# Laying out anew the order of every engine's work within a pass of a software-pipelined decoder layer

## The chip, the cores and the metric

The kernel runs on one core of a Trainium2 chip. The metric is the device time in microseconds (us) of one execution. PE is TensorE (PEld its weight loads), DVE is VectorE, ACT is ScalarE, POOL is GpSimd, SP is SyncE, which in this kernel issues all DMA transfers (its queue is SPq in the rows).

## The reference, cut to what matters

```python
x = x + attn(layernorm(x))            # 16 heads; softmax over the QUERY axis: softmax(scores, axis=2)
x = x + xattn(layernorm(x), ctx)      # 16 heads; band mask |i-j| <= 64, softmax over keys
h = layernorm(x)                      # router: softmax over 8 experts, top 2, weights renormalised
x = x + ((h @ W[e] + p[e]) * w[e]).sum(top 2)
# x, ctx: (32, 128, 256) float32; all weights 256 x 256 (experts 8 x 256 x 256)
```

The self attention reshapes the projected rows directly to (heads, tokens, 16), so that its "heads" are groups of 8 rows; that is why its operands are laid out by transfers.

## The kernel before, in words

The 32 batches are 16 groups of two. Each group goes through five stages: PROJECT (layer norm 1, q1, k1, v1), SELF (self attention, o1), CROSS (layer norm 2, q2, k2, v2, cross attention), ROUTE (o2, layer norm 3, router), EXPERTS. Pass i of the program works on stage PROJECT of group i, SELF of group i-1, and so on to EXPERTS of group i-4. So there are 20 passes; passes 0 to 3 and 16 to 19 have fewer stages, passes 4 to 15 have all five. (Pass 0 begins at 0 us, pass 1 at 39.8, pass 2 at 65.1, pass 4 at 142.8, pass 10 at 421.9, pass 16 at 701.6.) The passes 5 to 15 are a loop on each engine.

Every product in high precision is three matmul groups: each operand is split into a rounded high part (ACT: `high_*`, a copy that rounds) and a low rest (DVE: `low_*`, a subtraction). In the lists below, a call is a piece of one stage:

- PE: `experts_half(0..15)` (three 512-column matmuls each, two halves fill the bank f0 to f7), `turn_*` (four transposes), `project_*` (six matmuls a part), `self_scores(u)`, `self_weights(u)`, `cross_scores(u)`, `cross_turn(u)`, `cross_attend(u)` for the eight units u of two heads, `route` (the logits).
- ACT: `self_exps(u)` and `cross_exps(u)` (four exponentials of 128x128 each), `scale_second(q)` and on DVE `sum_first(q)` (the experts' outputs, of the second and of the first batch), `copy_turned(even u)`, `spread_r`, `copy_r`, `base`.
- DVE: `self_max(u)`, `cross_max(u)` (four masked reductions), `self_invert(u)`, `copy_turned(odd u)`, `route` (about 22 small dependent instructions), `normalize1..3`, `add_x1`, `add_x2` (each with the layer norm's statistics), `copy_w_row`, `lay_k1` (a copy of 128x2048), `divide_o2`.
- POOL: `deviation1..3` (a sum and a power for a layer norm), `sum_second` (eight adds), `weigh_v`, `residual1/2`; in pass 0 also `clear_operands` (memsets of five tiles) and `clear_v2`.
- SP: `lay_k2`, `lay_q2`, `lay_k1`, `lay_q1` (six transfers each, from 128 partitions to every fourth row of the attention's operands), `spread_w`, `load_context`, `load_x`, `store`.

Each engine takes its list strictly in order, in every pass the same one, and calls wait on semaphores for each other. What does not take part in a pass is skipped. PSUM has seven banks that are handed round by hand: `BANK_USERS` is PE's order of first writes with the stage and the bank of each, and `freed_before(i, name)` makes a writer wait until the bank's previous user has been read. The space for exponentials has three places, so `self_exps(u)` waits for `self_weights(u-3)` and `cross_exps(u)` for `cross_turn(u-3)`.

Of the kernel before, what the change touches and what calls it, by code (L numbers as in the profile page):

```python
# [36 lines left out]


BANK_USERS = [
    ("f0", EXPERTS, 4), ("turn_ctx", CROSS, 1), ("f1", EXPERTS, 3), ("f2", EXPERTS, 6), ("f3", EXPERTS, 2),  # L40
    ("s0", SELF, 5), ("s1", SELF, 0), ("f4", EXPERTS, 3), ("f5", EXPERTS, 1), ("turn_h2", CROSS, 4),
    ("f6", EXPERTS, 2), ("f7", EXPERTS, 4), ("o2", ROUTE, 6), ("k2", CROSS, 3), ("s2", SELF, 4),
    ("q2", CROSS, 2), ("s3", SELF, 5), ("s4", SELF, 3), ("s5", SELF, 1), ("v2", CROSS, 0),
    ("turn_h3", ROUTE, 4), ("s6", SELF, 6), ("turn_h1", PROJECT, 5), ("logits", ROUTE, 2), ("s7", SELF, 4),
    ("k1", PROJECT, 0), ("q1", PROJECT, 6), ("c0", CROSS, 3), ("c1", CROSS, 5), ("c2", CROSS, 4),
    ("t0", CROSS, 1), ("c3", CROSS, 0), ("c4", CROSS, 2), ("t1", CROSS, 3), ("v1", PROJECT, 1),
    ("t2", CROSS, 5), ("c5", CROSS, 4), ("attended", CROSS, 6), ("c6", CROSS, 0), ("t3", CROSS, 3),
    ("turn_o1", SELF, 2), ("t4", CROSS, 5), ("c7", CROSS, 1), ("t5", CROSS, 3), ("o1", SELF, 4),
    ("t6", CROSS, 2), ("t7", CROSS, 1), ("turn_r", CROSS, 2),
]  # L50


def decoder_layer(nc, x, ctx, wq1, bq1, wk1, bk1, wv1, bv1, wo1, bo1,
# [71 lines left out]
    with stack:  # L125
# [208 lines left out]
        def _(sp):  # L334
# [43 lines left out]
            def iteration(i):  # L378
# [54 lines left out]
                lay_k1()  # L433
                lay_q1()
                load_x()
# [11 lines left out]
        def _(pool):  # L447
# [105 lines left out]
            pipeline(pool, iteration)  # L553

# [2 lines left out]
        def _(act):  # L557
# [41 lines left out]
            def iteration(i):  # L599
# [165 lines left out]
                cross_exps(3)  # L765
                cross_exps(4)
                copy_turned(2)
                cross_exps(5)
                high_o1()
                cross_exps(6)  # L770
                copy_turned(4)
# [10 lines left out]
        def _(dve):  # L782
# [58 lines left out]
            def iteration(i):  # L841
# [270 lines left out]
                sum_first(3)  # L1112
                add_x2()
                self_invert(0)
                self_max(2)
                self_invert(1)
                low_k2()
                normalize3()
                self_max(3)
# [3 lines left out]
                normalize1()
                split_first()
                self_max(5)
                low_h3()
                self_invert(3)
                self_max(6)
                add_v2()
                self_invert(4)  # L1130
                low_h1()
                router_max()
                self_max(7)
                self_invert(5)
                route()
                cross_max(0)
                self_invert(6)
                self_invert(7)
                cross_max(1)
                copy_w_row()  # L1140
                low_k1()
                cross_max(2)
                cross_max(3)
                cross_max(4)
                low_q1()
                copy_turned(1)
                cross_max(5)
                cross_max(6)
                add_v1()
                copy_turned(3)  # L1150
                low_o1()
                cross_max(7)
                copy_turned(5)
                split_later()
                lay_k1()
                invert_r()
                copy_turned(7)
                add_x1()
                divide_o2()
                normalize2()  # L1160

# [4 lines left out]
        def _(pe):  # L1166
# [38 lines left out]
            def iteration(i):  # L1205
# [190 lines left out]


                experts_half(0)
                experts_half(1)
                turn_ctx()  # L1400
                experts_half(2)
                experts_half(3)
                experts_half(4)
                experts_half(5)
                experts_half(6)
                self_scores(0)
                experts_half(7)
                self_scores(1)
                experts_half(8)
                experts_half(9)  # L1410
                experts_half(10)
                turn_h2()
                experts_half(11)
                experts_half(12)
                experts_half(13)
                experts_half(14)
                project_out2(0)
                experts_half(15)
                project_out2(1)
                project_k2(0)  # L1420
                project_k2(1)
                self_scores(2)
                project_q2(0)
                project_q2(1)
                self_weights(0)
                self_scores(3)
                self_scores(4)
                self_scores(5)
                project_v2(0)
                self_weights(1)  # L1430
                turn_h3()
                self_weights(2)
                self_scores(6)
                project_v2(1)
                turn_h1()
                route()
                self_scores(7)
                self_weights(3)
                self_weights(4)
# [31 lines left out]
                cross_attend(4)
                cross_attend(5)
# [32 lines left out]
```

How the kernel before makes its waits and increments, by code:

```python
    def wait(eng, sem, value):  # L113
        if not isinstance(value, int) or value > 0:
            eng.wait_ge(sem, value)
# [1 line left out]
    def wait_alone(eng, sem, value):  # L118
        if not isinstance(value, int) or value > 0:
            eng.wait_ge(sem, value)
            eng.sem_inc(passed[eng.engine], 1)
# [210 lines left out]
        @block.sync  # L333
# [13 lines left out]
                for r in range(2):  # L347
                    to = (r + b) % 2
                    sp.dma_start(o2_raw[b][to * P // 2:(to + 1) * P // 2], o2_rows[r]).then_inc(later_weights_in, 16)
            for n in names[FIRST_WEIGHTS:7]:
                sp.dma_start(w_raw[n], w_dram[n].rearrange("(c p) n -> p c n", p=P)).then_inc(later_weights_in, 16)
            sp.dma_start(router_raw, router).then_inc(router_in, 16)
            for k in range(2 * C):
                c, some = k // 2, slice(k % 2 * EX // 2, (k % 2 + 1) * EX // 2)
                sp.dma_start(e_raw[k].rearrange("p (e n) -> p e n", n=D),
                             experts[some, c * P:(c + 1) * P, :].rearrange("e p n -> p e n")).then_inc(experts_in, 16)
            sp.wait_ge(zeros_ready, 4)
            def lay_part(n, split, target, j, part):
# [72 lines left out]
                lay_k1()  # L433
                lay_q1()
                load_x()
            for i in range(FIRST):
                iteration(i)
            with sp.Fori(FIRST, LAST - 1) as i:
                iteration(i)
            for i in range(LAST - 1, NG + STAGES - 1):
                iteration(i)
            sp.wait_ge(stored, 16 * NG)
```

## Time and profile before

| | before |
|---|---|
| median of 3 runs | 834.68 us (833.36 to 835.04) |
| profiled execution: time, span | 833.52 us, 831.7 us |
| busy: PE, DVE, ACT, POOL | 715.3, 666.6, 603.3, 210.8 us |
| passes 4 to 15, all stages | 142.8 us to 701.6 us, 46.57 us each |
| chain that ended last, by engine | PE 58%, DVE 19%, ACT 12%, issue 7% |

The span is that of the instructions; the profiled execution's own time is 1.8 us longer. No single engine fills a pass; which one decides changes within it, so the order of the lists is what is to be read.

### The profile page before, as it was taken

Reading aid. Unit: us, or ns where it says so; the run is one execution under the profiler, and the core shown is the slowest. Engines: PE = TensorE matmul, PEld = TensorE weight load, DVE = VectorE, ACT = ScalarE, POOL = GpSimd, SP = SyncE. Lnnn points to the kernel's source line nnn. Section 1 sums busy time; section 2 is a strip of 40 time slices with the busy share of each in tenths; the row PEclk is TensorE's granted clock in tenths of the full one; section 3 lists DMA queues with packets and bytes.
Section 4 is the critical chain, followed back from the end, with each engine's and each line's share of the span. In section 5 each row is a group of like instructions: output and inputs, shape, how many; then the busy total and the mean of one; then the engine's idle time right before and its main releaser. Section 6 shows DMA issues by size and latency. Waiting matters only on the chain.

```text
span 831.7 us, 21096 instructions
## 1 busy us (share of the span) xinstructions
PE 715.3 (86%) x5954; PEld 587.8 (71%) x5954; DVE 666.6 (80%) x2519; ACT 603.3 (73%) x2610; POOL 210.8 (25%) x296
## 2 busy tenths in 40 slices
PE   0367888989898998989898999989898999988677
PEld 0346676868677786868787777878687777767456
DVE  7757788897978888897979788897979788776643
ACT  2465878696969788796969778786969788783632
POOL 7001112314131232314131232314131232214032
PEclk9778999999999999999999999999999999989598
DMA  7514332231423332231423333231413333201100
GB/s 190 163 35 137 87 103 78 78 110 39 113 73 89 101 88 79 84 103 40 112 63 89 101 88 91 81 95 47 112 56 89 101 88 90 72 19 46 45 13 13
DMA packets 79337, 68.68 MB, mean 83 GB/s; under 512 B 12984, under 2 KB 79296, under 8 KB 79296
## 3 DMA queue, kind: packets, MB, share of 16 engines
q1 hardware_dynamic: 79296, 68.20, 29.4%
q8 instruction: 18, 0.29, 0.1%
q14 instruction: 23, 0.19, 0.1%
HBM read 13.38 MB, written 4.19 MB: 21 GB/s over the span
## 4 chain that ended last, share of the span: by engine, by line
PE 58%; DVE 19%; ACT 12%; issue 7%; POOL 2%; SPq 1%; DMA 1%; DVEq 0%; POOLq 0%; ACTq 0%
PE bank L1324 21%; ACT space L589 10%; PE bank L1198 9%; PE bank L1271 6%; PE bank L1186 5%; PE bank L1287 4%; PE bank L1176 4%; PE bank L1227 3%; PE bank L1259 3%; DVE bank L880 2%; DVE nmax L827 2%; DVE h L821 1%; PE small L1245 1%; DVE q_split L803 1%; DVE space L889 1%
## 5 line engine op out<-in xcount | busy, mean ns | idle before, releaser
L589 ACT ACTIVATE space<-bank,nmax 128x128 f32<-128x128 f32 x1024 | 367.6, 416 | 41.9 <-DVE nmax L880 23.8
L589 ACT ACTIVATION_READ_ACCUMULATOR space<-bank,nmax 128x1 f32 x1024 | 258.7, 255 | 0.0
L1324 PE MATMUL bank<-w_experts,turned_h 128*128 128x512 f32 x768 | 199.0, 403 | 0.0
L1324 PEld LDWEIGHTS bank<-w_experts,turned_h 128*128 128x128 f32 x768 | 140.2, 191 | 27.8
L880 DVE CUSTOM_DVE_ANT_0 bank<-bank,mask 128x128 f32<-128x128 f32 x512 | 131.8, 324 | 13.3 <-PE bank L1259 12.2
L661 ACT ACTIVATE space<-bank,r_c 128x256 f32<-128x256 f32 x128 | 55.1, 472 | 85.8 <-PE bank L1324 71.4
L515 POOL TENSOR_TENSOR space<-space 128x256 f32<-128x256 f32 x128 | 95.0, 742 | 75.9 <-ACT space L661 61.4
L1271 PE MATMUL bank<-ident,space 128*128 128x128 f32 x512 | 86.9, 302 | 14.6 <-ACT space L589 14.6
L827 DVE TENSOR_REDUCE nmax<-bank 128x4 f32<-128x512 f32 x128 | 85.5, 679 | 10.9 <-PE bank L1227 10.9
L536 POOL TENSOR_TENSOR o<-v,w_tok 128x512 f32<-128x512 f32 x16 | 17.0, 1060 | 288.6 <-DMA w_tok<-w_row 288.6
L1271 PEld LDWEIGHTS bank<-ident,space 128*128 128x128 f32 x512 | 60.7, 151 | 32.0 <-ACT space L589 21.9
L1245 PE MATMUL small<-space,rsum 128*32 128x128 f32 x1024 | 49.6, 290 | 27.6 <-DVE rsum L871 27.5
L880 DVE DVE_READ_ACCUMULATOR2_ANT nmax<- 128x1 f32 x512 | 72.5, 142 | 0.0
L902 DVE SCALAR_TENSOR_TENSOR space<-bank,r_c,space 128x256 f32<-128x256 f32 x128 | 61.8, 483 | 12.3 <-PE bank L1324 7.3
L1227 PE MATMUL bank<-qs,ks 128*128 128x256 f32 x256 | 56.9, 331 | 12.8 <-issue 11.4
L1259 PE MATMUL bank<-ks,qs 128*128 128x256 f32 x256 | 58.1, 335 | 7.0 <-DMA qs<-q_split 6.1
L1198 PE MATMUL bank<-w_v,turned_in 128*128 128x256 f32 x384 | 61.8, 299 | 0.0
L1186 PE MATMUL bank<-turned_in,w_k 128*128 128x256 f32 x384 | 55.0, 294 | 4.6 <-DVE turned_in L795 4.5
L1198 PE MATMUL bank<-w_o,turned_o 128*128 128x256 f32 x384 | 57.5, 294 | 1.5 <-DVE turned_o L795 1.4
L1198 PEld LDWEIGHTS bank<-w_o,turned_o 128*128 128x128 f32 x384 | 53.3, 197 | 5.5 <-DVE turned_o L795 2.1
L1227 PEld LDWEIGHTS bank<-qs,ks 128*128 128x128 f32 x256 | 41.1, 199 | 22.3 <-issue 18.2
L1186 PEld LDWEIGHTS bank<-turned_in,w_k 128*128 128x128 f32 x384 | 50.2, 198 | 8.7 <-DVE w_v L788 4.5
(116 smaller groups left out, 1214.2 us busy)
## 6 DMA issues: line engine op xcount, KB each, us to landing
qs<-q_split SPq DMA_DIRECT2D x192, 128.0 KB, 2.4
ks_in<-k_split SPq DMA_DIRECT2D x96, 128.0 KB, 2.4
ks<-k_split SPq DMA_DIRECT2D x96, 128.0 KB, 2.4
x_in<-in_x SPq DMA_DIRECT2D x16, 256.0 KB, 2.7
c_in<-in_ctx SPq DMA_DIRECT2D x16, 256.0 KB, 3.0
out<-space SPq DMA_DIRECT2D x16, 256.0 KB, 2.2
space<-in_L_ffn_expert_weights SPq DMA_DIRECT2D x3, 512.0 KB, 7.2
w_tok<-w_row SPq DMA_DIRECT2D x64, 4.0 KB
```

The costliest lines, as they stand in the source:

```text
L515: nc.gpsimd.tensor_tensor(y[:, 1, :], y[:, 1, :], scaled[:, e % 4, :], ALU.add)\
L589: last = nc.scalar.activation(e[:, u % SLOTS, hh, b, :], scores[:, col:col + P], ACT.Exp, bias=nmax[:, u, hh * PAIR + b:hh * PAIR + b + 1] ...
L827: nc.vector.tensor_reduce(nmax[:, u, :], scores.rearrange("p (s a) -> p s a", a=P), AX.X, ALU.max, negate=True).then_inc(maxed, 1)
L880: last = nc.vector.tensor_tensor_reduce(block, block, mask[:], 1.0, MASKED, ALU.add, ALU.min, nmax2[:, u, s:s + 1])
L902: nc.vector.scalar_tensor_tensor(out=y[:, 0, :], in0=bank[:, bank_of(f"f{2 * q}"), (e % 2) * D:(e % 2 + 1) * D], scalar=r_c[:, 0, e:e + 1] ...
L1186: last = nc.tensor.matmul(bank[:, bank_of(name), m * TOK2:(m + 1) * TOK2], weights[:, wp, c, m * P:(m + 1) * P], turned[:, xp, c, :], star ...
L1198: last = nc.tensor.matmul(bank[:, bank_of(name), b * D:(b + 1) * D], turned[:, xp, c, b * TOK:(b + 1) * TOK], weights[:, wp, b, c, :] if l ...
L1227: last = nc.tensor.matmul(bank[:, bank_of(f"s{u}"), hh * TOK2:(hh + 1) * TOK2], ks1[:, e, :], qs1[:, :, :, t:t + 8], start=True, stop=True)
L1245: last = nc.tensor.matmul(w_sum[tile:tile + BLOCK, :], rsum1[:, at:at + BLOCK], e1[:, u % SLOTS, hh, b, :], start=(u == 0), stop=(u == UNI ...
L1259: last = nc.tensor.matmul(bank[:, bank_of(f"c{u}"), hh * TOK2:(hh + 1) * TOK2], qs2[:, e, :], ks2[:, :, e, :], start=True, stop=True)
L1271: last = nc.tensor.transpose(bank[:, bank_of(f"t{u}"), col:col + P], e2[:, u % SLOTS, hh, b, :], ident[:])
L1324: last = nc.tensor.matmul(bank[:, bank_of(f"f{f}"), :], turned_h3[:, xp, c, b * TOK:(b + 1) * TOK], WE[:, wp, c, col:col + 2 * D], start=( ...
```

## The change

The lists of all five engines and the bank table are written in another order. The calls, their instructions and the number of transfers are the same; the router's chain on DVE (`route`) stays one piece. Below, the changed parts; calls that keep their place are left out.

```diff
 # SP
-load_context()
 lay_k2()
 lay_q2()
+load_context()
+spread_w()
 store()
-spread_w()
 # POOL
 deviation1()
-clear_operands()
+deviation3()
 sum_second()
-deviation3()
 weigh_v()
 residual2()
 residual1()
+deviation2()
+clear_operands()
 clear_v2()
-deviation2()
 # ACT
 high_ctx()
 high_o2()
 scale_second(0)
-scale_second(1)
 self_exps(0)
 high_h2()
-scale_second(2)
-scale_second(3)
 self_exps(1)
 high_k2()
+scale_second(1)
 self_exps(2)
+scale_second(2)
 high_q2()
+high_h3()
+scale_second(3)
 self_exps(3)
-high_h3()
+high_h1()
 self_exps(4)
-high_h1()
+router_exps()
 self_exps(5)
-router_exps()
...
 copy_turned(6)
 spread_r()
+base()
 copy_r()
-base()
 # DVE
+self_max(0)
 sum_first(0)
 low_o2()
-self_max(0)
 low_ctx()
+sum_first(1)
 self_max(1)
 statistics1()
 low_h2()
-sum_first(1)
-sum_first(2)
-sum_first(3)
+self_max(2)
 add_x2()
 self_invert(0)
+sum_first(2)
+self_max(3)
 low_k2()
 normalize3()
+self_invert(1)
+sum_first(3)
+normalize1()
...
 copy_turned(5)
-split_later()
-lay_k1()
+add_x1()
 invert_r()
 copy_turned(7)
-add_x1()
+split_later()
+lay_k1()
 divide_o2()
 normalize2()
```

PE's new list, in full (E is `experts_half`, S `self_scores`, W `self_weights`, c `cross_scores`, t `cross_turn`, a `cross_attend`):

```
E0 turn_ctx S0 E1 E2 E3 E4 E5 S1 E6 S2 turn_h2 E7 out2(0,1) k2(0,1) E8 E9 E10 S3 E11 q2(0) E12 S4
E13 E14 q2(1) E15 turn_h3 S5 v2(0) W0 W1 v2(1) turn_h1 S6 route S7 W2 W3 k1(0,1) W4 q1(0,1) c0 c1
W5 W6 W7 c2 v1(0) t0 c3 v1(1) c4 t1 a0 t2 c5 a1 turn_o1 t3 a2 c6 t4 c7 out1(0) a3 t5 out1(1) a4 a5
t6 t7 a6 a7 turn_r
```

The rest of DVE's new list, from `normalize1` on: self_max(4), low_q2, low_h3, self_max(5), self_invert(2), add_v2, self_max(6), self_invert(3), low_h1, router_max, self_max(7), self_invert(4), route, self_invert(5), self_invert(6), cross_max(0), self_invert(7), cross_max(1), split_first (pass 0 only), copy_w_row, low_q1, cross_max(2), cross_max(3), copy_turned(1), low_k1, cross_max(4), cross_max(5), add_v1, copy_turned(3), low_o1, cross_max(6), cross_max(7), copy_turned(5), and then as in the diff. In the bank table, the experts' eight results now use banks 4, 2, 1, 2, 1, 4, 3, 6 (before 4, 3, 6, 2, 3, 1, 2, 4).

## Rows read from the trace of the kernel before

**Rows 1.** Windows of passes 10, 17, 18: length, busy PE PEld DVE ACT POOL, clock, DMA share, GB/s.

```profile
421.90:468.30 46.40, 42.89 (x375) 35.11 (x374) 39.81 (x157) 36.86 (x162) 12.17 (x17) 1.00 0.31 85
...
747.10:791.70 44.60, 34.93 (x240) 28.22 (x237) 29.24 (x124) 23.45 (x92) 9.22 (x13) 0.81 0.15 42
791.70:813.70 22.00, 16.59 (x80) 13.79 (x77) 8.28 (x18) 5.95 (x13) 6.82 (x10) 0.86 0.04 13
```

**Rows 2.** Timeline of PE, pass 10: start, us, engine, line, instructions [idle before].

```profile
421.90 1.65 PE L1324 MATMUL bank<-w_experts,turned_h 128*128 128x512 f32 x6
...
441.77 0.66 PE L1176 MATMUL bank<-ident,h 128*128 128x128 f32 x4
442.72 0.43 PE L1245 MATMUL small<-space,rsum 128*32 128x128 f32 x8 [0.29 <-DVE rsum L871]
443.08 0.53 PE L1227 MATMUL bank<-qs,ks 128*128 128x256 f32 x2
...
444.16 0.60 PE L1176 MATMUL bank<-ident,h 128*128 128x128 f32 x4
```

**Rows 3.** Timeline of DVE, passes 10 and (last row) 11.

```profile
424.91 0.73 DVE L821 TENSOR_SCALAR h<-x,moments,rstd 128x256 f32<-128x256 f32 x2 [1.40 <-POOL rstd L469]
...
447.42 0.17 DVE L930 RECIPROCAL r_rsum<-r_sum 128x2 f32<-128x2 f32 x1 [0.18 <-ACT r_exp L678]
...
451.60 0.30 DVE L880 CUSTOM_DVE_ANT_0 bank<-bank,mask 128x128 f32<-128x128 f32 x1
...
464.90 1.22 DVE L1099 CAST ks<-ks_in 128x2048 fp32r<-128x2048 f32 x1
...
466.81 0.69 DVE L889 COPY space<-bank 128x512 f32<-128x512 f32 x1 [0.44 <-PE bank L1271]
467.42 0.68 DVE L1067 TENSOR_TENSOR x<-bank,x_o 128x512 f32<-128x512 f32 x1
...
469.24 0.69 DVE L1091 TENSOR_TENSOR o<-bank,o 128x512 f32<-128x512 f32 x1
```

**Rows 4.** Timeline of ACT, pass 10.

```profile
446.66 0.29 ACT L678 ACTIVATE r_exp<-bank,r_nmax 128x8 f32<-128x8 f32 x1
...
452.74 0.37 ACT L589 ACTIVATE space<-bank,nmax 128x128 f32<-128x128 f32 x1 [1.18 <-DVE nmax L880]
```

**Rows 5.** Timelines of DVE, POOL and PE in passes 0 and 1.

```profile
5.99 10.65 DVE L821 TENSOR_SCALAR h<-x_in,moments,rstd 128x256 f32<-128x256 f32 x2 [1.26 <-POOL rstd L469]
...
5.90 1.80 POOL L528 MEMSET ks_in<- 128x2048 f32 x1
...
17.51 1.26 POOL L472 TENSOR_TENSOR x_o<-x_in,brow 128x512 f32<-128x512 f32 x1
...
39.79 1.62 PE L1227 MATMUL bank<-qs,ks 128*128 128x256 f32 x6 [11.39 <-issue]
```

**Rows 6.** Transfers of passes 0 and 10: issues, time to landing, a step of the chain.

```profile
9.54 0.43 SPq L344 DMA_DIRECT2D brow<-in_L_xattn_bo  x1
...
25.92 3.83 SPq L364 DMA_DIRECT2D ks_in<-k_split  x6
...
brow<-in_L_xattn_bo SPq DMA_DIRECT2D x1, 128.0 KB, 4.9
...
33.02 2.43 DMA qs<-q_split
...
461.22 3.75 SPq L364 DMA_DIRECT2D qs<-q_split  x6
```

**Rows 7.** The chain that ended last, passes 10 and 17.

```profile
423.99 3.50 PE bank L1324 x15
...
434.10 0.71 PE bank L1198 x6
...
764.35 1.68 DVE h L821 x2
```

**Rows 8.** Timeline of PE, pass 18.

```profile
808.51 1.11 PE L1176 MATMUL bank<-ident,h 128*128 128x128 f32 x4 [3.94 <-DVE h L821]
```

More of the change, by code:

```diff
@@ L39 @@
 BANK_USERS = [
[L40 to L49, printed above, removed]
+    ("f0", EXPERTS, 4), ("turn_ctx", CROSS, 5), ("s0", SELF, 0), ("f1", EXPERTS, 2), ("f2", EXPERTS, 1),
+    ("s1", SELF, 6), ("f3", EXPERTS, 2), ("s2", SELF, 3), ("turn_h2", CROSS, 4), ("o2", ROUTE, 1),
+    ("k2", CROSS, 5), ("f4", EXPERTS, 1), ("f5", EXPERTS, 4), ("s3", SELF, 0), ("q2", CROSS, 1),
+    ("f6", EXPERTS, 3), ("s4", SELF, 4), ("f7", EXPERTS, 6), ("turn_h3", ROUTE, 3), ("s5", SELF, 2),
+    ("v2", CROSS, 5), ("turn_h1", PROJECT, 3), ("s6", SELF, 6), ("logits", ROUTE, 1), ("s7", SELF, 5),
+    ("k1", PROJECT, 0), ("q1", PROJECT, 2), ("c0", CROSS, 6), ("c1", CROSS, 1), ("c2", CROSS, 3),
+    ("v1", PROJECT, 4), ("t0", CROSS, 6), ("c3", CROSS, 2), ("c4", CROSS, 1), ("t1", CROSS, 5),
+    ("attended", CROSS, 3), ("t2", CROSS, 0), ("c5", CROSS, 6), ("turn_o1", SELF, 5), ("t3", CROSS, 0),
+    ("c6", CROSS, 1), ("t4", CROSS, 2), ("c7", CROSS, 5), ("o1", SELF, 0), ("t5", CROSS, 4), ("t6", CROSS, 6),
+    ("t7", CROSS, 0), ("turn_r", CROSS, 2),
 ]
@@ L765, in iteration @@
                 cross_exps(3)
+                copy_turned(2)
                 cross_exps(4)
-                copy_turned(2)
+                high_o1()
                 cross_exps(5)
-                high_o1()
+                copy_turned(4)
                 cross_exps(6)
-                copy_turned(4)
                 cross_exps(7)
@@ L1109, in iteration @@
                 low_h2()
[L1110 to L1112 removed]
+                self_max(2)
                 add_x2()
                 self_invert(0)
[L1115 to L1116 removed]
+                sum_first(2)
+                self_max(3)
                 low_k2()
                 normalize3()
[L1119 removed]
+                self_invert(1)
+                sum_first(3)
+                normalize1()
                 self_max(4)
                 low_q2()
+                low_h3()
+                self_max(5)
                 self_invert(2)
[L1123 to L1126, printed above, removed]
+                add_v2()
+                self_max(6)
                 self_invert(3)
[L1128 to L1130 removed]
                 low_h1()
@@ L1133, in iteration @@
                 self_max(7)
+                self_invert(4)
+                route()
                 self_invert(5)
-                route()
+                self_invert(6)
                 cross_max(0)
-                self_invert(6)
                 self_invert(7)
                 cross_max(1)
+                split_first()
                 copy_w_row()
-                low_k1()
+                low_q1()
                 cross_max(2)
                 cross_max(3)
+                copy_turned(1)
+                low_k1()
                 cross_max(4)
-                low_q1()
-                copy_turned(1)
                 cross_max(5)
-                cross_max(6)
                 add_v1()
@@ L1151, in iteration @@
                 low_o1()
+                cross_max(6)
                 cross_max(7)
                 copy_turned(5)
+                add_x1()
+                invert_r()
+                copy_turned(7)
                 split_later()
                 lay_k1()
-                invert_r()
-                copy_turned(7)
-                add_x1()
                 divide_o2()
@@ L1398, in iteration @@
                 experts_half(0)
+                turn_ctx()
+                self_scores(0)
                 experts_half(1)
-                turn_ctx()
                 experts_half(2)
@@ L1404, in iteration @@
                 experts_half(5)
+                self_scores(1)
                 experts_half(6)
-                self_scores(0)
+                self_scores(2)
+                turn_h2()
                 experts_half(7)
-                self_scores(1)
+                project_out2(0)
+                project_out2(1)
+                project_k2(0)
+                project_k2(1)
                 experts_half(8)
@@ L1411, in iteration @@
                 experts_half(10)
-                turn_h2()
+                self_scores(3)
                 experts_half(11)
+                project_q2(0)
                 experts_half(12)
+                self_scores(4)
                 experts_half(13)
                 experts_half(14)
-                project_out2(0)
+                project_q2(1)
                 experts_half(15)
[L1419 to L1427, printed above, removed]
+                turn_h3()
                 self_scores(5)
                 project_v2(0)
+                self_weights(0)
                 self_weights(1)
-                turn_h3()
-                self_weights(2)
-                self_scores(6)
                 project_v2(1)
                 turn_h1()
+                self_scores(6)
                 route()
                 self_scores(7)
+                self_weights(2)
                 self_weights(3)
-                self_weights(4)
                 project_k1(0)
                 project_k1(1)
+                self_weights(4)
                 project_q1(0)
@@ L1449, in iteration @@
                 cross_scores(2)
+                project_v1(0)
                 cross_turn(0)
                 cross_scores(3)
+                project_v1(1)
                 cross_scores(4)
                 cross_turn(1)
-                project_v1(0)
+                cross_attend(0)
                 cross_turn(2)
                 cross_scores(5)
-                cross_attend(0)
-                project_v1(1)
+                cross_attend(1)
+                turn_o1()
+                cross_turn(3)
+                cross_attend(2)
                 cross_scores(6)
-                cross_turn(3)
-                turn_o1()
-                cross_attend(1)
                 cross_turn(4)
-                turn_router()
                 cross_scores(7)
-                cross_attend(2)
+                project_out1(0)
                 cross_attend(3)
                 cross_turn(5)
-                project_out1(0)
                 project_out1(1)
```

3 lines of the change are left out of this document (2 added, 1 removed).

## The prediction

> **What bounds the kernel now.** I read the windows of whole passes first. In pass 10 PE is busy 42.9 us of 46.4, DVE 39.8, ACT 36.9 [rows 1]: no engine is full, so the order decides. The passes 4 to 15 repeat this within 0.3 us; 12 x 46.57 us are 559 of the 832 us. Then I read the timelines of PE, DVE and ACT through pass 10 beside the chain of waits, and found three parts.
>
> First, from 421.9 to about 441.8 PE runs almost without a gap; DVE and ACT follow it. Then the lists get in each other's way: `self_weights(2)` starts 0.95 us after `turn_h3` did, a turn that takes about 0.44, as its inverted sums stand behind `low_q2` on DVE; `turn_h1` starts at 444.16 and the router's chain on DVE at 447.42 [rows 2, 3]. Second, that chain holds DVE to 451.60, 4.2 us; ACT stands 1.18 us at its end, before the first cross exponential at 452.74 [rows 3, 4]. Third, from 451.60 DVE works nearly without a gap up to the last `copy_turned`, which ends at 467.42, and PE's last `cross_attend` and `turn_r` hang on that: the next pass begins 0.9 us later, at 468.3 [rows 1, 3]. So the pass is: time to the router's chain (25.5), the chain (4.2), DVE's rest (15.8), PE's tail (0.9).
>
> **The change part by part, all five stages.** Nothing is added, so every term is a wait that goes or comes.
>
> *Up to the router.* PE's new list has before `turn_h1` what the old one has, less `self_scores(6)` and `self_weights(2)` (0.36 us each), and without the stall of 0.95 - 0.44 = 0.5 [rows 2]. `turn_h1` then starts at 22.26 - 0.72 - 0.5 = 21.0 us into the pass. For this PE may wait nowhere earlier. I followed the banks: E6 needs `scale_second(0)` (ready about 4.5, PE there at 5.2), E8 needs `add_x2`'s first instruction (9.65 against 10.2), project_q2 needs `sum_first(2)` (12.7 against 13.2), E12 needs the third exponentials (13.3 against 14.0), S4 needs `scale_second(2)` (14.2 against 14.7). All hold, by 0.4 to 0.7 us. From `turn_h1` to the router's chain it was 3.26 us. Now ACT has only one exponential unit (1.4 us) between `high_h1` and the router's, PE one S before the logits, DVE one maximum before the chain; link by link this gives 3.1 to 3.3, so I keep 3.26. The chain starts at 24.3 instead of 25.5, 1.2 us earlier.
>
> *The router's chain*: unchanged, 4.2 us, ends at 28.5. ACT has by then done its self exponentials and q1, k1 at about 29.3 to 29.6, just as the first cross maxima come; so ACT is second in line there and no further gain is to be had.
>
> *After it.* DVE's work up to `copy_turned(7)` was 15.82 us less 0.86 idle (0.44 of it at the end) = 14.96. The 128x2048 copy of `lay_k1` (1.13 from start to start) goes behind it, `add_x1` with its statistics (467.42 to 469.24, 1.82) comes before it: 15.65 [rows 3]. 28.5 + 15.65 + 0.9 = 45.0. I saw few waits of DVE in the new order (t1, t3, t5, c5 and o1 each come 0.1 to 1.1 us ahead of it), and allow 0.3 for those that just miss: **45.3 us a pass**, 1.27 less.
>
> *What pays for the new order of the tail.* `normalize2` waited 1.40 us for POOL [rows 3]; with `add_x1` four calls earlier POOL's 2.3 us are covered, and that puts the next pass's first maxima early enough for S0 ahead of E1. `base` now runs in the gap while PE turns r, and `copy_r` after it. Cover that is given up: S0 comes 1.1 us into the pass, before it was 5.4. It needs q1 laid: SP issued these six by 461.22 + 3.75 = 464.97, 2.4 us to landing, 467.4 [rows 6]. In the new pass they start after `lay_k1` again, with `spread_w` and `store` ahead, and land about 44.0, where S0 stands at 46.4. Behind that waits all of PE. `load_context` and `store` moved on SP cost 0.4 us each and nobody waits.
>
> *POOL.* `deviation3` now stands before `sum_second`, so the eight adds (0.87 us each) start about 11.8 and run to about 21, over `normalize3` and `normalize1`, which before met POOL idle. What that costs is seen once: in pass 17 such a pair took 1.68 instead of 0.73 us under POOL's add [rows 3, 7]. At most 0.95 each, on DVE; behind the two there are about 1.0 and 0.55 us in which DVE waits for E13 and for project_v2. I put nothing beyond the 0.3 above. The Trainium skill (SBUF — State Buffer, "two separate sides") says that the pair of ports is locked for a whole instruction and the other engine blocks: by that rule a pair waits up to one add for each of its two instructions, 1.5 us, and the row of pass 17 agrees in kind.
>
> Twelve passes give 15.2 us.
>
> **Pass 0.** The first normalize took 10.65 us instead of 0.7, from 5.99 to 16.64, exactly while POOL cleared the operands (from 5.90) [rows 5]. With `clear_operands` behind `residual1` that is free, and the weights' splits on DVE with it. But POOL now first waits for the bias rows: 9.54 + 4.9 = 14.4, then 1.26 for x_o1; the four memsets that SP waits for took 10.5 and end at 26.2. SP starts laying at 26.3 instead of 25.92; the last q1 transfer goes 7.1 later and lands in 2.43: 35.8 [rows 5, 6]. The other path, the weights' splits and the copy of k1 on DVE, comes to about 33.5 from the same rows' spans. Self attention starts at 35.8 instead of 39.79: **-4.0**. Bounds: if the splits are slowed by the memsets as the normalize was, nothing is won; if SP's wait is hidden, 5.5. The same page says that DVE work with two SBUF inputs is blocked only by POOL work that reads SBUF, and memsets don't; no row here shows it.
>
> **The short passes.** Passes 2 and 3 have the same wait for POOL before `normalize2`: -0.75 each, -1.5. Pass 16: -1.0, from the router's start alone. Pass 17: its chain ran through o2, `normalize3` (ended 766.03, 18.9 into the pass) and `turn_h3`. Now o2 is eight halves earlier and `turn_h3` waits for PE alone: 16 x 0.70 + 6 x 0.71 + 2 x 0.44 = 16.3, **-2.5** [rows 7]. Pass 18: `turn_h3` was at 808.51, 16.8 in, after an idle 3.94; now 16 x 0.70 + 2 x 0.71 + 0.9 at E8, which waits for `add_x2`, = 13.5: -3.3 [rows 7, 8]. Pass 19: f1 and f3 share bank 2, so E6 waits for `scale_second(0)`, behind the router's chain and `base`: +0.8; a shorter gap before the logits gives back 0.6. Together **-3.1**.
>
> **Sum.** 15.2 + 4.0 + 1.5 + 1.0 + 2.5 + 3.1 = 27.3. 833.5 - 27.3 = 806.2; the median lies 1.2 above the profiled execution: 807.4.
>
> **The rivals.**
> - *The tail's chain is looser* (0.15). DVE, ACT and PE hand each other t0 to t7, and several hand-overs hold by only 0.1 to 0.2 us (t1 before `copy_turned(1)`, `low_k1` before t2, `cross_max(4)` and (6) before ACT). Against it: these are pitches measured start to start. If each of five misses by 0.2, a pass is 46.3: 12 x 1.0 back, 819.
> - *DVE is starved by POOL* (0.12). In pass 0 normalize's first instruction waited through several memsets on end, not one [rows 5]. If `normalize3` waits until `sum_second` pauses (about 17.0), the router slips 1.1 us: 46.4 a pass, 820. Against it: the adds wait for each other by semaphore, memsets don't.
> - *S0 is too early* (0.06), the one on the other side. If q1 lands after 46.4, all of PE waits behind S0, in 15 passes. From 2.4 us later than I reckon it costs its full lateness; to lose the whole gain it must be 2.4 + 27.3 / 15 = 4.2 us late. At 5 us late: 833.5 + 12 = 847. Only a late `w_laid` can do it, since SP has `spread_w` in front of both lays.
> - *No change* (0.04): the bound is DVE's load, 39.8 of 46.4, and what is won before the router is lost behind it: only the ends remain, minus what the tail costs, 830 to 836.
>
> **How the numbers follow.** Forecast 0.58: 807.4, its own range 800 to 815 (45.3 +- 0.5 a pass, pass 0 between 0 and -5.5). The first two rivals reach 820; I end the range at 823. Not more than 0.1 lies above, some 0.08 below 798. A measurement of this kernel tells about 0.2% from nothing. Faster 0.87, same 0.04, slower 0.09.
>
> **What would show it.** Right: passes of 45.0 to 45.6 us; the router's chain starts 24.3 us in; PE without idle up to `turn_h1`; the first `h` of pass 0 under 1 us; first self scores near 36; `turn_h3` of pass 18 at 13.5 in. Wrong: a row of PE's idle before S0 (transfer), before c5, t2 or c6 (tail), `h` instructions of over 1 us in each pass with POOL's adds beside them, or split instructions of pass 0 of several us.

## The result, and the profile after

The changed kernel takes 806.7 us (median of 4 runs, 805.5 to 807.34), the kernel before 834.23 in the same session: a ratio of 0.967, 95% interval 0.965 to 0.969. The prediction said 807.4 and faster. The profiled execution took 806.43 us with a span of 804.7 (831.7 before), so the spans differ by 27.0 us; the steps of the prediction sum to 27.3.

First the page of the changed kernel: busy time, and the engines on the chain that ended last.

```profile
PE 696.5 (87%) x5954; PEld 573.2 (71%) x5954; DVE 669.5 (83%) x2519; ACT 603.2 (75%) x2610; POOL 223.3 (28%) x296
...
PE 53%; ACT 18%; DVE 16%; issue 7%; SPq 3%; POOL 2%; DMA 1%; ACTq 0%; DVEq 0%; POOLq 0%
```

DVE and ACT work as long as before (666.6 and 603.3 us). PE's 715.3 us became 696.5 for the same 5954 matmuls: busy time also grows with slow stretches, and from 138 to 700 us the mean granted clock was 0.98 before and is 1.00 now (windows of both traces). On the chain ACT has risen from 12% to 18% and PE fallen from 58% to 53%. Now the windows of passes 10, 17, 18 and 19, columns as in [rows 1].

```profile
410.06:455.33 45.27, 42.06 (x375) 34.91 (x374) 40.80 (x157) 36.84 (x163) 13.15 (x18) 1.00 0.32 87
...
726.50:768.00 41.50, 32.49 (x240) 26.21 (x238) 27.98 (x120) 23.29 (x93) 8.00 (x11) 0.88 0.16 46
768.00:785.60 17.60, 15.34 (x78) 12.50 (x77) 8.90 (x18) 5.20 (x11) 6.74 (x10) 0.98 0.00 1
785.60:804.70 19.10, 14.25 (x49) 10.88 (x49) 7.53 (x31) 4.76 (x14) 5.87 (x8) 0.77 0.08 27
```

Pass 10 holds the same instructions on PE (375 matmuls in both) in 45.27 instead of 46.40 us; over passes 4 to 15 the mean is 45.29, before 46.57. Where inside the pass it comes from is seen in the timelines of PE and DVE.

```profile
410.06 0.95 PE L1324 MATMUL bank<-w_experts,turned_h 128*128 128x512 f32 x3
...
430.73 0.60 PE L1176 MATMUL bank<-ident,h 128*128 128x128 f32 x4
...
444.33 0.43 PE L1287 MATMUL bank<-space,v 128*32 128x128 f32 x8 [1.01 <-ACT space L589]
...
433.99 0.17 DVE L930 RECIPROCAL r_rsum<-r_sum 128x2 f32<-128x2 f32 x1
...
438.17 0.30 DVE L880 CUSTOM_DVE_ANT_0 bank<-bank,mask 128x128 f32<-128x128 f32 x1
...
454.43 1.40 DVE L1099 CAST ks<-ks_in 128x2048 fp32r<-128x2048 f32 x1
```

`turn_h1` starts 20.67 us into the pass (22.26 in [rows 2]), the router's chain 23.93 us in (25.5 in [rows 3]), the first cross maximum 28.1, and the next E0 (455.33) 0.90 us after `copy_turned(7)` has given way to the cast. In the window up to `turn_h1` PE is busy all 20.67 us.

```profile
410.06:430.73 20.67, 20.67 (x139) 18.08 (x138) 18.04 (x42) 12.85 (x47) 8.56 (x14) 1.00 0.22 61
```

The start: timelines of DVE, POOL, SP and PE in pass 0.

```profile
5.92 0.74 DVE L821 TENSOR_SCALAR h<-x_in,moments,rstd 128x256 f32<-128x256 f32 x2 [1.26 <-POOL rstd L469]
...
13.93 1.28 POOL L472 TENSOR_TENSOR x_o<-x_in,brow 128x512 f32<-128x512 f32 x1 [8.05 <-DMA brow<-in_L_xattn_bo]
15.15 1.80 POOL L528 MEMSET ks_in<- 128x2048 f32 x1
16.89 5.26 POOL L528 MEMSET qs<- 128x4096 f32 x2
...
21.83 1.11 DVE L788 SCALAR_TENSOR_TENSOR w_q<-space,w_q 128x256 fp32r<-128x256 f32 x2
...
25.73 3.83 SPq L364 DMA_DIRECT2D ks_in<-k_split  x6
...
35.34 1.65 PE L1227 MATMUL bank<-qs,ks 128*128 128x256 f32 x6 [15.34 <-DMA qs<-q_split]
```

The first `h` takes 0.74 us instead of 10.65 [rows 5]. SP lays at almost the old moment [rows 6], and the first self scores start at 35.34, 4.45 us earlier. They wait for the last transfer of q1 now. In the kernel before they started at 39.79, right behind the copy of k1, which stood behind the late splits of the weights (timeline of DVE in the kernel before):

```profile
38.47 1.22 DVE L1099 CAST ks<-ks_in 128x2048 fp32r<-128x2048 f32 x1
```

### The profile page after: what moved, and what is told of

Same layout as the page of the kernel before. It is cut to its first block, busy times and chain, and to the rows that moved or that the text cites. A ratio compares the mean times of both kernels' runs of the same rounds, so it can differ in the third digit from the quotient of the medians.

```text
span 804.7 us, 21107 instructions
## 1 busy us (share of the span) xinstructions
PE 696.5 (87%) x5954; PEld 573.2 (71%) x5954; DVE 669.5 (83%) x2519; ACT 603.2 (75%) x2610; POOL 223.3 (28%) x296
## 4 chain that ended last, share of the span: by engine, by line
PE 53%; ACT 18%; DVE 16%; issue 7%; SPq 3%; POOL 2%; DMA 1%; ACTq 0%; DVEq 0%; POOLq 0%
PE bank L1324 23%; ACT space L589 15%; PE bank L1198 8%; PE bank L1186 5%; PE bank L1271 4%; PE bank L1176 4%; PE bank L1259 3%; DVE bank L880 2%; PE bank L1227 2%; DVE space L889 2%; SPq L364 2%; DVE stats L810 2%; PE bank L1287 2%; DVE x L1067 1%; DVE turned_o L795 1%
## 5 line engine op out<-in xcount | busy, mean ns | idle before, releaser
L589 ACT ACTIVATION_READ_ACCUMULATOR space<-bank,nmax 128x1 f32 x1024 | 255.7, 253 | 0.0
L1324 PE MATMUL bank<-w_experts,turned_h 128*128 128x512 f32 x768 | 205.1, 403 | 0.8 <-DVE x L978 0.8
L1271 PE MATMUL bank<-ident,space 128*128 128x128 f32 x512 | 81.5, 285 | 9.6 <-ACT space L589 4.8
L902 DVE SCALAR_TENSOR_TENSOR space<-bank,r_c,space 128x256 f32<-128x256 f32 x128 | 61.8, 483 | 30.8 <-PE bank L1324 27.3
L1227 PE MATMUL bank<-qs,ks 128*128 128x256 f32 x256 | 61.8, 333 | 20.6 <-DMA qs<-q_split 15.3
L1271 PEld LDWEIGHTS bank<-ident,space 128*128 128x128 f32 x512 | 57.2, 143 | 25.8 <-issue 13.3
L467 POOL TENSOR_SCALAR rstd<-moments 128x2 f32<-128x2 f32 x48 | 25.1, 524 | 180.8 <-DVE moments L814 180.8
L1287 PE MATMUL bank<-space,v 128*32 128x128 f32 x1024 | 51.6, 284 | 24.9 <-ACT space L589 11.1
L580 ACT ACTIVATE q_split<-bank,bcol 128x256 fp32r<-128x256 f32 x64 | 28.0, 510 | 49.7 <-PE bank L1186 49.7
L1227 PEld LDWEIGHTS bank<-qs,ks 128*128 128x128 f32 x256 | 44.4, 202 | 26.7 <-DMA qs<-q_split 15.4
L1198 PE MATMUL bank<-w_v,turned_in 128*128 128x256 f32 x384 | 57.5, 286 | 0.0
```

Source lines behind the costliest of these rows:

```text
L589: last = nc.scalar.activation(e[:, u % SLOTS, hh, b, :], scores[:, col:col + P], ACT.Exp, bias=nmax[:, u, hh * PAIR + b:hh * PAIR + b + 1] ...
L902: nc.vector.scalar_tensor_tensor(out=y[:, 0, :], in0=bank[:, bank_of(f"f{2 * q}"), (e % 2) * D:(e % 2 + 1) * D], scalar=r_c[:, 0, e:e + 1] ...
L1198: last = nc.tensor.matmul(bank[:, bank_of(name), b * D:(b + 1) * D], turned[:, xp, c, b * TOK:(b + 1) * TOK], weights[:, wp, b, c, :] if l ...
L1227: last = nc.tensor.matmul(bank[:, bank_of(f"s{u}"), hh * TOK2:(hh + 1) * TOK2], ks1[:, e, :], qs1[:, :, :, t:t + 8], start=True, stop=True)
L1271: last = nc.tensor.transpose(bank[:, bank_of(f"t{u}"), col:col + P], e2[:, u % SLOTS, hh, b, :], ident[:])
L1287: last = nc.tensor.matmul(attended[tile:tile + 2 * HD, col:col + P], v2_by_head[:, b, e, :], e2_t[:, u % 2, hh, b, :], start=(u % 2 == 0), ...
```

## The experiments

A pass below is the mean of passes 4 to 15. Each run stood beside runs of the kernel before on the same chip; ratios are to those.

**The memsets' place, undone and alone.** `clear_back` puts `clear_operands` back, `clear_alone` moves it in the kernel before.

```diff
 deviation1()
+clear_operands()      # clear_back, in the changed kernel
 ...
 residual1()
 deviation2()
-clear_operands()
```

> The changed kernel with POOL's clear_operands back in its old place, right after deviation1; nothing else. If the start's gain is the normalize of pass 0 no longer standing under POOL's memsets, that normalize takes some 10 us again, the first self scores come near 39.8 us, and the time is 4.4 us above the changed kernel: 811. Rival: the earlier first scores come from the other moves in pass 0 (q1 before k1 on ACT and DVE, add_x1, the SP list): then 807.

> The kernel before with only clear_operands moved, to behind residual1. Same theory: 4 to 4.4 us below the kernel before, 830; first self scores near 35.5 us, passes of 46.6 us as before. Rival: 834. If the splits of the weights were slowed by the memsets as the normalize was, the first scores would stay near 39.8 too.

Measured: `clear_back` 813.21 us, ratio 0.975 (0.973 to 0.977), pass 45.29; `clear_alone` 829.21 us, ratio 0.993 (0.992 to 0.995), pass 46.53. Moved alone the call is worth 3.9 us by the spans (831.7 to 827.8) and 5.1 by the medians (834.31 to 829.21). `clear_alone` has its first self scores at 35.26, as expected. Undone in the changed kernel the move costs 6.5 us (813.2 against 806.7), 2 us more than the start had gained, and the first self scores come at 43.26, where 39.8 was expected. The timelines of DVE and POOL in `clear_back` say why.

```profile
6.01 12.68 DVE L821 TENSOR_SCALAR h<-x_in,moments,rstd 128x256 f32<-128x256 f32 x2 [1.25 <-POOL rstd L469]
...
5.93 1.80 POOL L528 MEMSET ks_in<- 128x2048 f32 x1
7.67 5.25 POOL L528 MEMSET qs<- 128x4096 f32 x2
12.87 3.51 POOL L528 MEMSET ks<- 128x4096 f32 x1
16.32 0.96 POOL L528 MEMSET rsum<- 128x1040 f32 x1
17.25 1.29 POOL L472 TENSOR_TENSOR x_o<-x_in,brow 128x512 f32<-128x512 f32 x1
```

The normalize pair starts at 6.01 and ends at 18.69, just after the last of six POOL instructions that follow each other without a pause (18.54). Its first instruction takes 11.41 us, until the fifth of them has ended, and the second waits for the sixth, `residual1` (17.25), which now joins the row. So DVE is held 2 us longer than in [rows 5]. About 1.5 us more come from the new order of DVE: `low_h1` stands before the first splits of the weights, and the split of w_q starts at 21.27 instead of 17.67. Passes 1 to 3 give 1.8 us back.

In the kernel before DVE got in sooner, after three memsets and after one more (timelines of DVE and POOL in the kernel before):

```profile
12.97 3.67 DVE L821 TENSOR_SCALAR h<-x_in,moments,rstd 128x256 f32<-128x256 f32 x1
...
12.84 3.65 POOL L528 MEMSET ks<- 128x4096 f32 x1
```

This is the second instruction of the pair. It waits for one memset, and that memset takes 3.65 us, in `clear_back` 3.51. The Trainium skill (SBUF — State Buffer, "Who interferes with whom") says that a `tensor_scalar` can run in a mode that uses the pair of ports which DVE shares with GpSimd, and that whoever issues first has the pair for its whole instruction while the other is blocked; the trace agrees, and adds that a waiting DVE can be passed over between POOL instructions that follow closely, three memsets long in one kernel and five in the other. What decides when it gets in is not shown. The same page says that DVE work with two SBUF inputs contends with POOL work that reads SBUF, not with POOL work that only writes. The splits of the weights show both: in the changed kernel a pair takes 1.08 us at 10.82 with POOL idle and 1.11 at 21.83 beside memsets, in the kernel before it takes 1.98 at 17.67 beside `residual1`, which reads two tiles.

**The two halves of the new order.** `first_new` has the new lists of all engines up to the router and the old ones behind; `second_new` the reverse. The bank table of each half goes with its half, and the memsets' new place is in both.

```diff
# first_new: PE, lists of the changed kernel up to c0, then of the kernel before
 E0 turn_ctx S0 E1 ... turn_h1 S6 route S7 W2 W3 k1(0,1) W4 q1(0,1)
-c0 c1 W5 W6 W7 c2 v1(0) t0 c3 v1(1) c4 t1 a0 t2 c5 ...
+c0 c1 W5 W6 W7 c2 t0 c3 c4 t1 v1(0) t2 c5 a0 v1(1) ...
```

> The new order up to the router's chain on each engine, the old order behind it (banks handed round to suit; POOL all new; clear_operands late). My theory: the pass gains where the router's chain starts 1.3 us earlier, but without the new tail normalize2 waits 1.4 us for POOL again, DVE's first maxima and add_x2 come later, and E8 waits about 0.75 us for add_x2. A pass of 46.0 us, in all 834 - 12 x 0.55 - 4.4 for the start - 3 to 5 for the last passes = 819. Rival (the gain belongs to the tail): passes of 46.5 us, 829.

> The old order up to the router's chain, the new one behind it (banks handed round to suit; deviation3 behind sum_second as before; clear_operands late). My theory: DVE's rest takes its 15.7 us from wherever the router's chain ends, and that ends where it did: passes of 46.5 to 46.8 us, only the start's 4.4 us are won, 829 to 831. Rival (the gain belongs to the tail): passes of 45.5 us, 816.

Measured: `first_new` 810.06 us, ratio 0.971 (0.969 to 0.972), pass 45.73, `turn_h1` 21.42 us in and 24.27 from there to the next E0. `second_new` 832.32 us, ratio 0.9975 (0.9965 to 0.9984), pass 46.74, `turn_h1` 22.24 in, 24.47 behind. The first half gave more than expected (819 us with passes of 46.0), the second less (829 to 831). So the first half alone gives 0.84 us a pass, the second alone costs 0.17, and together they give 1.28. The second half is no gain of its own: from `turn_h1` on, the changed kernel needs 24.60 us against 24.14 (444.16 to 468.30) in [rows 1, 2]. It pays by what it does for the next pass. With the old tail DVE waits for POOL in front of `normalize2` and PE then waits at E8 (timelines of DVE and PE in `first_new`):

```profile
414.89 0.74 DVE L821 TENSOR_SCALAR h<-x,moments,rstd 128x256 f32<-128x256 f32 x2 [1.40 <-POOL rstd L469]
...
422.73 2.37 PE L1324 MATMUL bank<-w_experts,turned_h 128*128 128x512 f32 x9 [0.30 <-DVE x L978]
```

Without these waits `turn_h1` is 0.75 us earlier, 0.3 of which the tail takes back. What the bank table or the list of a single engine is worth no run shows.

**`turn_h1` late.** `h1_late` is the changed kernel with S6 and W2 ahead of `turn_h1` again, as in the kernel before.

```diff
 project_v2(1)
-turn_h1()
+self_weights(2)
 self_scores(6)
+turn_h1()
 route()
 self_scores(7)
-self_weights(2)
```

> The changed kernel with self_scores(6) and self_weights(2) ahead of turn_h1 on PE again, two pieces of 0.36 us; the other lists as they are. If the path runs through turn_h1, route and the router's chain on DVE, each pass is 0.7 us longer: 12 x 0.7 and some in passes 3 and 16, 8 to 10 us above the changed kernel, 815 to 817. Rival: the router's chain has slack in the new order and DVE's or ACT's load sets the pass: below 2 us more, 807 to 809.

Measured: 820.42 us, ratio 0.984 (0.983 to 0.985), pass 46.10, 0.81 more than after. `turn_h1` is at 21.49 us in, 0.82 later, and the router's chain at 24.74. What `turn_h1` loses, the pass loses. The run does not single out the router's chain, though: ACT now waits 0.78 us in front of `high_h1`, and the chain that ended last goes from `turn_h1` through ACT's exponentials to 448.5, where the router's chain on DVE ends as well. Pass 1 became 2.95 us longer besides, which is most of why the total was beyond the expectation.

**The cast ahead of the last `copy_turned`.** `lay_early` keeps `add_x1` early but has `split_later` and `lay_k1` before `invert_r` and `copy_turned(7)`, where they stood before.

```diff
 add_x1()
-invert_r()
-copy_turned(7)
 split_later()
 lay_k1()
+invert_r()
+copy_turned(7)
```

> The changed kernel with DVE's lay_k1 (the copy of 128x2048) ahead of invert_r and copy_turned(7), not behind. If DVE's work up to copy_turned(7) sets the end of the pass, the pass is 1.1 us longer, 820; if the copy also blocks behind POOL's residual1, which runs at that time, up to 2.2 us longer, 833. Rival: PE's own tail (turns, attends, out1) sets the end and the copy is hidden: 807.

Measured: 860.92 us, ratio 1.033 (1.030 to 1.036), pass 49.31: 4.0 us more than after, where 1.1 to 2.2 were expected. The timelines of DVE, POOL and PE show two reasons, and a window behind them a third.

```profile
433.26 2.13 DVE L1099 CAST ks<-ks_in 128x2048 fp32r<-128x2048 f32 x1
...
433.05 1.26 POOL L472 TENSOR_TENSOR x_o<-x_in,brow 128x512 f32<-128x512 f32 x1 [6.56 <-DVE stats L810]
...
436.26 0.47 PE L1287 MATMUL bank<-space,v 128*32 128x128 f32 x8 [2.60 <-DVE space L889]
...
437.43 1.63 PE L1324 MATMUL bank<-w_experts,turned_h 128*128 128x512 f32 x3
...
436.30:440.00 3.70, 3.70 (x21) 3.06 (x22) 1.34 (x3) 1.47 (x5) 0.00 (x0) 0.54 0.12 43
```

The cast, 1.22 us alone [rows 3], takes 2.13 because `x_o` of POOL started 0.21 us ahead of it. PE stands 2.60 us for `copy_turned(7)`. After that idle the granted clock is 0.54, close to the lower of the two levels (1.2 of 2.4 GHz), and E0 takes 1.63 us instead of 0.95. So one call in the wrong place costs its own length, POOL's instruction in front of it, and the clock. Of all calls tried this one has the largest price for its place, and the prediction had it only in passing, as a copy that goes behind the last `copy_turned`.

**POOL's adds.** `short_adds` keeps all eight adds of `sum_second` and their semaphores and makes each 8 columns wide.

```diff
-nc.gpsimd.tensor_tensor(y[:, 1, :], y[:, 1, :], scaled[:, e % 4, :], ALU.add)
+nc.gpsimd.tensor_tensor(y[:, 1, 0:8], y[:, 1, 0:8], scaled[:, e % 4, 0:8], ALU.add)
```

> The changed kernel with sum_second's eight adds on POOL only 8 columns wide instead of 256, so the second batch's expert sums are left out for the other columns. It takes away POOL's hold on the shared port while normalize3 and normalize1 run. If that hold costs DVE and the pass, normalize3's pair falls from 1.40 to 0.73 us and the pass by up to 0.4 us, 802; if DVE's waits for E13 and for project_v2 swallow it, as I argued, the pair falls just so and the time stays within 1 us, 806 to 807, except for about 0.7 us at the end of the program, where the last two adds are shorter.

Measured: 805.05 us, ratio 0.965 (0.964 to 0.967), span 804.3, pass 45.29: nothing. The timelines of DVE, first of after, then of `short_adds`, show the price and where it went.

```profile
424.27 1.40 DVE L821 TENSOR_SCALAR h<-x,moments,rstd 128x256 f32<-128x256 f32 x2
...
426.01 1.00 DVE L902 SCALAR_TENSOR_TENSOR space<-bank,r_c,space 128x256 f32<-128x256 f32 x2 [0.26 <-PE bank L1324]
```

```profile
424.92 0.72 DVE L821 TENSOR_SCALAR h<-x,moments,rstd 128x256 f32<-128x256 f32 x2
...
426.68 1.00 DVE L902 SCALAR_TENSOR_TENSOR space<-bank,r_c,space 128x256 f32<-128x256 f32 x2 [0.94 <-PE bank L1324]
```

The pair is 0.68 us shorter and the wait for E13 behind it 0.68 us longer. The adds wait for each other by semaphore and have pauses of 0.14 us between them, and there DVE does get in: 1.40 us for two instructions, not the length of the row of adds.

**A shorter router.** `route_short` leaves out the router's second choice, so the chain on VectorE is 0.9 us shorter.

```diff
-for j in range(2):
-    ... five steps: largest, equal, key, first, one-hot; for j == 0 also the rest
+... the five steps once
+nc.vector.tensor_copy(r_top[:, :, 1], r_top[:, :, 0])
+step(nc.vector.tensor_copy(r_hot[1][:], r_hot[0][:]))
```

> The changed kernel with the router's second choice left out: the second column of the top values and the second one-hot are copied from the first, so the output is not the reference's; the router's chain on VectorE is about 1.0 us shorter, all else is as after. My theory says that from turn_h1 on two chains of nearly one length run to the end of the pass, VectorE's own work and the one through ScalarE, so that a shorter VectorE alone brings little: pass 45.0 to 45.3 us (45.27 after), 803 to 807 us. The rival: VectorE alone sets the end of the pass, and the whole microsecond arrives there: pass about 44.3 us, 12 to 14 passes, near 794 us.

Measured: 804.32 us, ratio 0.964 (0.962 to 0.966), pass 45.26 against 45.29. The timeline of DVE in `route_short`:

```profile
434.09 0.17 DVE L930 RECIPROCAL r_rsum<-r_sum 128x2 f32<-128x2 f32 x1
...
437.93 0.30 DVE L880 CUSTOM_DVE_ANT_0 bank<-bank,mask 128x128 f32<-128x128 f32 x1 [0.57 <-PE bank L1255]
...
442.21 0.30 DVE L880 CUSTOM_DVE_ANT_0 bank<-bank,mask 128x128 f32<-128x128 f32 x1 [0.21 <-PE bank L1255]
```

From the chain's start to the first cross maximum it is 3.84 us instead of 4.18. DVE waits 0.57 us for PE's scores there and 0.21 for the fourth; its first `copy_turned` begins 9.36 us behind the chain's start (443.45), in the changed kernel 9.37 (443.36). The rival, that DVE alone sets the end of the pass, is out: its 0.9 us brought 0.04 us a pass. That the other chain is ACT's is read from the changed kernel's trace alone: there the chain that ended last goes through ACT's exponentials from 428.5 to 438.1, while DVE runs the router's chain, and the two end within 0.1 us of each other.

**A better start.** Two moves on POOL in the changed kernel: the memsets directly after `normalize1` has run, and `deviation2` ahead of `residual1`.

```diff
 def clear_operands():
+    pool.wait_ge(bcol_ready, 4)     # set on DVE behind normalize1
 ...
 deviation1()
+clear_operands()
 deviation3()
 ...
-residual1()
 deviation2()
-clear_operands()
+residual1()
```

> The changed kernel with clear_operands right after deviation1, but waiting for bcol_ready, so that the first normalize and the bias scaling run before the memsets; and deviation2 ahead of residual1. SP's wait for the cleared operands then ends at 20.3 instead of 25.7 us, and the next bound is DVE's split of the experts' weights, which wait for their transfers, and the copy of k1 behind them: first self scores at 33.5 instead of 35.3 us. In pass 2 normalize2 no longer waits for residual1 and the first scores come 1 us earlier; in passes 4 to 15 nothing. 1.8 + 1.0 = 2.8 us below the changed kernel, 804. Rival: the memsets now meet the splits on DVE and slow them: 807 or more.

Measured: 803.87 us, ratio 0.964 (0.963 to 0.965), pass 45.29. Timelines of POOL and PE:

```profile
9.80 1.81 POOL L529 MEMSET ks_in<- 128x2048 f32 x1 [3.86 <-DVE bcol L1029]
...
32.89 1.62 PE L1228 MATMUL bank<-qs,ks 128*128 128x256 f32 x6 [12.85 <-DVE ks L1100]
```

The first self scores start 2.45 us earlier than after, and now wait for the copy of k1 on DVE, no longer for the transfer. From the first to the second `turn_ctx` it is 38.57 us instead of 39.7. It is the fastest version here with the full work, by 2.8 us over the changed kernel (medians; the spans differ by 3.8). By the ratios to the kernel before it is 2.3 us, and their intervals just touch.

**First half with the old tail, and POOL mended.** If `first_new` only suffers from POOL's order, that order can be mended directly.

```diff
# in first_new
 deviation1()
+clear_operands()      # with the wait of the better start
 ...
-residual1()
 deviation2()
+residual1()
```

> The first half of the new order (up to the router), the old order behind it, and on POOL two moves: clear_operands behind deviation1 with a wait for bcol_ready, and deviation2 ahead of residual1. In the run with the first half alone normalize2 waited 1.40 us for POOL's rstd in each pass, and E8 0.30 us after it. If the theory holds that POOL's place of deviation2 is what holds this wait, it falls by about 1.3 us, turn_h1 comes some 0.7 us earlier than the 21.4 us of that run, at about 20.7, and the pass is about 45.0 us (45.27 after, 45.73 in the run with the first half alone). With the 2.8 us that the start gained in the run with POOL's moves alone: about 800 us. The rival: what POOL does first only moves the wait to x_o or the next x_in, or TensorE is the bound up to turn_h1, so the pass stays at 45.7 and the time is near 807.

Measured: 811.85 us, ratio 0.973 (0.972 to 0.974), pass 45.91. Neither theory: it is worse than `first_new`. The timelines of DVE and POOL:

```profile
413.77 1.69 DVE L822 TENSOR_SCALAR h<-x,moments,rstd 128x256 f32<-128x256 f32 x2 [0.59 <-POOL rstd L469]
...
413.03 0.71 POOL L469 TENSOR_TENSOR rstd<-rstd,minus_half 128x2 f32<-128x2 f32 x1
413.71 1.29 POOL L472 TENSOR_TENSOR x_o<-x_in,brow 128x512 f32<-128x512 f32 x1
```

The wait for `rstd` fell from 1.40 to 0.59 us as meant, but now `x_o` starts 0.06 us before `normalize2`, and the pair takes 1.69 instead of 0.74 us. It ends 3.87 us into the pass, in `first_new` 3.74, and `turn_h1` starts 21.56 us in, where 20.7 was expected. POOL's 2.3 us have to be paid in front of `normalize2` in either order as long as `add_x1` is directly in front of it. That fits the prediction's reading of the tail, that `add_x1` four calls earlier is what covers them. Part of this pass went with the clock, too (windows of `combined`, then of `first_new`, over the same work):

```profile
443.80:446.80 3.00, 3.00 (x17) 2.90 (x15) 2.98 (x25) 3.00 (x18) 0.00 (x0) 0.51 0.06 6
```

```profile
443.96:446.96 3.00, 2.31 (x18) 1.83 (x17) 3.00 (x25) 3.00 (x18) 0.00 (x0) 1.00 0.06 6
```

In both runs PE had stood for 0.34, 0.72 and 0.53 us in the few microseconds before. Why only one of them was granted the lower clock there these runs don't settle; the shortest passes of `combined` took 45.83 to 45.86 us, still about 0.14 more than most of `first_new`'s, 45.69 to 45.74.

## Why the prediction was right, step by step

- **Up to the router, 21.0 and 24.3 us in.** Measured 20.67 and 23.93. The part between is 3.26, as carried over. `h1_late` confirms at full size that the pass hangs on `turn_h1` (0.82 in, 0.81 out). The 0.33 that I had too much lie in PE's busy time: up to `turn_h1` it was 21.96 us of the 22.26 before and is 20.67 now, 1.29 less, where I had taken 0.72 for the two calls and 0.5 for the stall. So the stall was 0.30 of idle, as the bracket in [rows 2] says, and the new interleaving is 0.57 shorter for the same calls (0.47 if the two calls are taken at the 0.82 of `h1_late`). Why, no run shows; the granted clock was 1.00 in both windows.
- **The router's chain, 4.2 us, and ACT second in line.** 4.18 measured, and `route_short` shows directly that no further gain was to be had by shortening it. By the chain of the trace ACT is not second but level with DVE there.
- **The rest of DVE, 15.65 + 0.3, and PE's tail, 0.9.** 438.17 to 454.43 is 16.26, so the allowance of 0.3 should have been 0.6: waits of 0.19 and 0.25 us are in the rows, and gaps of 0.2 to 0.4 without a named releaser. This is the rival of the looser tail at about a third of its size; PE had no idle in front of S0, so the rival of the early S0 did not show at all. Too little there and too much before the router cancel: 28.1 + 16.26 + 0.9 = 45.27, forecast 45.3. Twelve passes gave 15.3 us, forecast 15.2.
- **What pays for the tail.** `first_new` and `combined` show both halves of it: POOL's 2.3 us are paid before `normalize2` unless `add_x1` is early. What I had not seen is that the copy in `lay_k1` then stands between `add_x1` and POOL's `rstd`, and that POOL pays for that (below).
- **POOL's adds under the normalizes.** Put at nothing: 0.68 us of price, all of it swallowed (`short_adds`). The rival that starves DVE fell by the argument given: adds chained by semaphore let DVE in after one at most, the memsets after three or five.
- **Pass 0, -4.0.** Measured -4.45 (35.34 against 39.79). SP laid at 25.73 where 26.3 was reckoned, since `x_o` began at 13.93 and not at 14.4.
- **Passes 2 and 3, -1.5.** Wrong. Passes 1 to 3 together gave only 0.2 us: pass 1 was 0.5 and pass 3 1.1 us shorter, but pass 2 took 1.4 us more (39.7 against 38.3 from one `turn_ctx` to the next). The timelines of POOL, DVE and PE there:

```profile
62.06 1.26 POOL L472 TENSOR_TENSOR x_o<-x_in,brow 128x512 f32<-128x512 f32 x1 [7.18 <-DVE stats L810]
...
63.28 1.19 POOL L467 TENSOR_SCALAR rstd<-moments 128x2 f32<-128x2 f32 x1
...
62.22 2.19 DVE L1099 CAST ks<-ks_in 128x2048 fp32r<-128x2048 f32 x1
...
64.50 1.55 PE L1227 MATMUL bank<-qs,ks 128*128 128x256 f32 x6 [3.26 <-DVE ks L1099]
65.38 0.74 DVE L821 TENSOR_SCALAR h<-x,moments,rstd 128x256 f32<-128x256 f32 x2 [0.97 <-POOL rstd L469]
```

  The cast waits for `x_o` (2.19 instead of 1.2 us), `rstd` then waits for the cast (1.19 instead of 0.22), and both PE and `normalize2` wait for them. S0 starts 4.31 us after `turn_ctx`, in the kernel before 2.43; `normalize2` 5.19, before 4.23. The short passes have no expert work in front of S0 to hide this. The step took POOL's latency off the path by adding lengths taken alone; it is the failed step of the sum. About 1 us of S0's delay is this blocking: in `start_better`, where the cast takes 1.19 us, S0 comes 3.33 us after `turn_ctx`, and the pass is 1.1 us shorter. The other 0.9 us is the list itself: the cast stands behind `add_x1` now, in a pass in which it used to run before it. With the old tail (`first_new`) pass 2 takes 36.9 us.
- **Passes 16 to 18, -1.0, -2.5, -3.3.** Measured -0.6, -3.2 and -4.3. `turn_h3` of pass 17 starts 16.5 us in, where 16.3 was forecast; that of pass 18 at 781.78, 13.8 in, where 13.5 was forecast, and the only stop in front is the one at E8 (timeline of PE):

```profile
776.07 5.87 PE L1324 MATMUL bank<-w_experts,turned_h 128*128 128x512 f32 x24 [0.78 <-DVE x L978]
781.78 0.60 PE L1176 MATMUL bank<-ident,h 128*128 128x128 f32 x4
```

- **Pass 19, +0.2 on balance.** Measured +1.0, about what pass 18 had gained beyond its forecast. E0 to E15 are there one stretch of 48 matmuls without an idle, of 14.23 us at a mean clock of 0.77 over the pass, before 13.25 us at 0.88. That is the whole difference. The bank made nobody wait, as E6 came just after `scale_second(0)` had ended; I had charged the bank but not the clock.

The terms that missed are +1.3 (passes 1 to 3), +0.4 (16), +0.8 (19) on one side and -0.45 (0), -0.7 (17), -1.0 (18), -0.1 (4 to 15) on the other; together +0.25, and 27.3 less the 27.0 of the spans is 0.3. The total is right partly because these cancel. Shown by experiment in their mechanism are the steady pass, 15.3 of the 27.0 us, and the start, 4.45. The steady pass is right in size because two misses of 0.3 us cancel in it.

## What to carry to other kernels

In a kernel with in-order lists, find in the steady pass the one call from which everything behind hangs in a fixed length (here `turn_h1`) and move what is not needed by it behind it; price each move by start-to-start pitches. A part of the order that is a loss alone can pay beside another (the new tail: 0.17 us a pass lost alone, 0.44 gained behind the new first half), because it sets when the next pass's first results are there: undo halves, not only calls. And before DVE and POOL instructions are laid side by side, look up in the trace what each of the pair costs under the other, since lengths taken alone can miss it by a factor of five or more, on either engine.

## What the runs showed of the hardware that was not expected

- A normalize pair of 0.74 us took 12.68 us through six POOL instructions in a row (10.65 before, through four memsets), but under POOL's adds that wait for each other by semaphore only 1.40 us. The two cases differ in the pause between POOL's instructions (0.14 us or none) and in their length (0.74 us against up to 3.5); no run separates these. The order in which DVE gets in isn't fixed either: its first instruction waited through three memsets in one kernel and through five in the other.
- The blocking goes the other way too: POOL's `rstd` step of 128x2 values, 0.21 to 0.22 us in `first_new` and `combined`, takes 1.19 us when the 128x2048 cast of DVE has started before it (timeline of POOL in the changed kernel, pass 10).

```profile
454.71 1.19 POOL L467 TENSOR_SCALAR rstd<-moments 128x2 f32<-128x2 f32 x1
```

- A single idle of PE of 2.60 us was followed by a mean clock of 0.54 over the next 3.7 us at the start of pass 10 of `lay_early`, and one of 2.59 us by 0.50 at the start of pass 9, while the wait of 1.01 us in pass 10 of the changed kernel left it at 1.00.
